# Two gated cross-attention layers with expert FFNs: per-batch queries, scores from row tiles of the array, contiguous inputs and a two-stream second layer

## What was changed

1. **Queries per batch.** `WQ:0`, `KW:0` and their copies are gone. The rows come in five units (`UNITS`: half of batch 0, the other half, then whole batches). For each, ScalarE makes one copy `XT`, TensorE multiplies with the query weights (`Q`), and the queries are copied out rounded (`QR`) and in full (`QT`), on ScalarE but for `QR:0:4`. The keys for the maxima (`KR`) are made on VectorE for each batch, those for the scores (`KH`) once on GpSimd.
2. **Scores from four row tiles.** `S` makes the scores of a batch with four products that each use 32 of the array's rows (L798), into four banks; `SH` adds mask and shift (L805) once the maxima are transposed. The maxima (`SM`) use two of the same four banks. Sums (`SU`) and values (`PV`) are separate stages.
3. **Maxima** are split into two bf16 halves in place, in one operation (`halved`).
4. **Inputs** lie in DRAM as each transfer needs them, in contiguous pieces. All go through SyncE's queue; the first half of batch 0's rows stands first. The gates come with the weights, and tanh is made from an exponential, with the rest on VectorE (`TH`).
5. **GpSimd** takes over `C4`, `KH:0`, `WD`, one `PX` and a memset.
6. **Orders.** All four batches' attention now stands ahead of nearly all of `UP0` and `DN`; `UP0:3` to `UP0:11` follow one another on ScalarE.
7. **Layer two in streams.** The router's logits come as 16 more columns of `O:1` (weights `wr1c`, `wowr1`), in scores not yet normalised; the exponential applies the deviation. `UP1`, `SG`, `DN1` and the gates run per tile of 128 rows. The sums stand ahead of the values. Twelve products of zeros (`ID:0:12`) stand between `O:1:1` and `LN:3:0`; those of the start went from six to four, and behind `K:0:0`.

The table's rows are shown by engine below; of it the diff shows one line of each engine.

```diff
--- before.py
+++ after.py
@@ -48,65 +48,75 @@
...
+UNITS = [(0, 0, 2), (0, 2, 2), (1, 0, 4), (2, 0, 4), (3, 0, 4)]
+ENDS = {b: u for u, (b, j, n) in enumerate(UNITS)}
+
...
-        ID:0:6 K:0:0 WQ:0:0 WR:0:0 KW:0:0 LN:0:0 SM:0:0 SM:1:0 SM:2:0 SM:3:0 WR:1:0 V:0:0 NT:0:0 ST:0:0 LN:0:1
...
+        LN:0:0 K:0:0 ID:4:4 Q:0:0 V:0:0 SM:0:0 LN:0:1 SM:1:0 Q:0:1 SM:2:0 LN:0:2 SM:3:0 Q:0:2 NT:0:0 S:0:0
+        SH:0:0 SM:0:1 WR:0:0 SM:1:1 SU:0:0 PV:0:0 SM:2:1 WR:1:0 SM:3:1 LN:0:3 OX:0:0 O:0:0 NT:0:1 S:0:1 SH:0:1
...
+        LS:0:0 LA:0:0 SC:0:0 LS:0:1 K:0:0 M0:0:0 KR:0:0 LA:0:1 LS:0:2 KR:0:1 LA:0:2 SM:0:0 SM:1:0 LS:0:3 SM:2:0
+        SM:3:0 M0:0:1 NM:0:0 TH:0:0 LA:0:3 V:0:0 LS:0:4 SM:0:1 WR:0:0 SM:1:1 WG:0:0 WR:1:0 SM:3:1 SM:2:1 NM:0:1
...
+        def key_rows(eng, b):
+            is_read(eng, PQ, "K", 0)
+            eng.tensor_tensor(KR[:, b, :].rearrange("p (h k) -> p h k", h=H), spread(w("headcol"), 2, SK),
+                              spread(kcol[:, 0, SK * b:SK * b + SK], 1, H), ALU.mult).then_inc(kr_done[b], 1)
...
+            rows(0)
             weights_part(EARLY)
+            rows(1)
             sp.dma_start(mask0[64:96, 0:S], mask_t0[:, 0:S]).then_inc(mask_in[0], 16)
             weights_part(MASKING)
-            sp.dma_start(X[:, TB:2 * TB, :], x_dram[:, TB:2 * TB, :]).then_inc(x_in[1], 16)
+            rows(2)
+            weights_part(PROJECT)
             raw_rows(0)
-            weights_part(PROJECT)
             sp.dma_start(mask0[64:96, S:], mask_t0[:, S:]).then_inc(mask_in[1], 16)
-            sp.dma_start(wup[:], w_up.rearrange("g h f -> h g f")).then_inc(up_in, 16)
-            sp.dma_start(bup[:], b_up).then_inc(up_in, 16)
+            rows(3)
+            sp.dma_start(wup[:].rearrange("p g f -> p (g f)"), w_up).then_inc(up_in, 16)
+            sp.dma_start(bup[:], b_up).then_inc(bup_in, 16)
...
         @block.scalar
         def _(act):
-            act.dma_start(gate_in[:], gates).then_inc(gates_in, 16)
-            act.dma_start(X[:, 0:TB, :], x_dram[:, 0:TB, :]).then_inc(x_in[0], 16)
-            act.preload_act_table_set("exp_and_others")
-            act.wait_ge(gates_in, 16)
-            act.activation(g_tanh[:], gate_in[:], ACT.Tanh).then_inc(tanh_done, 1)
             act.preload_act_table_set("natural_log_exp_and_others")
             act.wait_ge(small_set, 1)
...
+                if name == "GT":
+                    act.wait_ge(w_in[EARLY], 16)
+                    act.activation(e_gate[:], w("gates"), ACT.Exp, scale=2.0).then_inc(gate_exp, 1)
...
+                    act.wait_ge(nb_done[b], 1)
+                    t = column(3, b)
+                    act.activation(p1[:, b, 0:R1], bank[MAX1[b]][:, D:D + R1], ACT.Exp, bias=nb1[:, b:b + 1],
+                                   scale=rstd[:, t:t + 1], accum_out=s1[:, b:b + 1]).then_inc(e1_done[b], 1)
...
+            def queries(u):
+                may_fill(pe, PQ, "Q", u)
+                is_read(pe, TP, "LN", 0, u)
+                fill(PQ)(pe.matmul(bank[PQ][:, 0:128 * UNITS[u][2]], w("wq0"), XT[:, unit_cols(u)], start=True, stop=True))
...
             def scores(b):
 
                 if b == 0:
-                    for k in (ST0, ST1, SM0, SM1):
-                        is_read(pe, k, "KW", 0)
-                is_read(pe, TP, "LN", 0, b)
-                for c in range(NC):
-                    k = ST0 + c % 2
-                    may_fill(pe, k, "ST", 0, b, c)
+                    pe.wait_ge(kh_done, 1)
+                is_read(pe, PQ, "Q", ENDS[b])
+                for k in SCORES:
+                    may_fill(pe, k, "ST", 0, b)
+                for c in EXP_ORDER:
+                    r = slice(32 * c, 32 * c + 32)
+                    pe.matmul(bank[SCORES[c]][:], KH[0][r, 128 * b:128 * b + 128], QT[r, 128 * near_tile(b):128 * near_tile(b) + S], start=True,
+                              stop=False, tile_position=(32 * c, 0))
+
+            def shifts(b):
+                is_read(pe, TP, "NT", 0, b)
+                for c in EXP_ORDER:
                     r = slice(128 * c, 128 * c + 128)
-                    pe.matmul(bank[k][:], KW[:, b, r], XT[:, b % DEPTH, :], start=True, stop=False)
-                    if c == 0:
-                        is_read(pe, TP, "NT", 0, b)
-                    fill(k)(pe.matmul(bank[k][:], w16("shift_rows")[:, r], shift[0][:, b, :], start=False, stop=True))
+                    fill(SCORES[c])(pe.matmul(bank[SCORES[c]][:], w16("shift_rows")[:, r], shift[0][:, b, :], start=False,
+                                              stop=True))
...
+            def shifts1(j):
...
+            def exps_of(layer, b, c):
...
+            def sums(layer, b):
+
...
+                for c in EXP_ORDER:
...
+                        is_read(pe, SCORES[c], "ST", 0, b)
+                    ins = pe.matmul(bank[k][32 * c:32 * c + 32, 0:n], w("ones_blk"), exps_of(layer, b, c),
+                                    start=True, stop=True, tile_position=(0, 32 * c))
+                fill(k)(ins)
...
+            def attend(layer, b):
...
+                pe.matmul(bank[k][:, 0:D], ident, X2B[:, j, :], start=True, stop=False, skip_group_check=True)
+                is_read(pe, TURN1[j], "XT2", j)
+                pe.matmul(bank[k][:, D:D + R1], X2BT[:, j, :], wr1c[:], start=False, stop=False, skip_group_check=True)
+
+            def project1(j):
+
+                k = MAX1[j]
+                is_read(pe, PQ, "WR", 3)
                 is_read(pe, SUM1[j], "PV", 1, j)
-                fill(k)(pe.matmul(bank[k][:, 0:D], AT1[:, j, :], w("wo1"), start=False, stop=True))
+                fill(k)(pe.matmul(bank[k][:, 0:D + R1], AT1[:, j, :], w("wo1", R1), start=False, stop=True,
+                                  skip_group_check=True))
...
+            idles_done = [0]
+
+            def idle_products(k, products):
+
+                before = idles[idles_done[0]][1]
+                idles_done[0] += 1
+                pe.wait_ge(idle_set, 1)
+                if before:
+                    pe.wait_ge(read_out[k], before)
                 for _ in range(products):
                     pe.matmul(bank[k][:], idle[:, 0:128], idle[:], start=True, stop=True)
...
+                if name == "TH":
+                    dve.wait_ge(gate_exp, 1)
+                    link(dve.tensor_scalar(e_gate[:], e_gate[:], 1.0, None, ALU.add))
+                    link(dve.reciprocal(g_tanh[:], e_gate[:]))
+                    dve.tensor_scalar(g_tanh[:], g_tanh[:], -2.0, 1.0, ALU.mult, ALU.add).then_inc(tanh_done, 1)
```

More of the change, by code:

```diff
@@ L115, in bank_uses @@
 def bank_uses(stages):
-    uses = {k: {} for k in range(8)}
+    uses, idles = {k: {} for k in range(8)}, []
     def use(k, *key):
@@ L350, in columns @@
-        def columns(a, b):
-            return slice(column(a, b), column(a, b) + (TB if a < 2 else 1))
         @block.sync
@@ L527, in inverse_sums @@
[L527 to L535 removed]
+                k = TURN1[b] if layer else SU
@@ L930, in down1, with up1 @@
-            def down1(c):
-                first, last = c == down1_order[0], c == down1_order[-1]
+                may_fill(pe, k, "TG", j)
+                pe.wait_ge(g3_done[j], 1)
+                fill(k)(pe.transpose(bank[k][:].bitcast(BF16)[0:3 * R1, 0:128],
+                                     upper(g3[:, j, :, :].rearrange("p a r -> p (a r)")), w16("ident16")))
+            def up1(p, j):
+                if p == 0:
+                    pe.wait_ge(up1_in, 16)
+                    is_read(pe, TURN1[j], "LN", 3, j)
+                k = SCORE1[p % 2]
+                may_fill(pe, k, "UP1", p, j)
+                for i, c in enumerate(PAIRS1[p]):
+                    ins = pe.matmul(bank[k][:, 128 * i:128 * i + 128], wup1[:, 128 * c:128 * c + 128],
+                                    XT1[:, 2, 128 * j:128 * j + 128], start=True, stop=True)
+                fill(k)(ins)
@@ new lines, in spread_gate @@
+            def spread_gate(p, j):
+                k = SUM1[p % 2]
+                may_fill(pe, k, "SG", p, j)
+                is_read(pe, TURN1[j], "TG", j)
+                for i, c in enumerate(PAIRS1[p]):
+                    ins = pe.matmul(bank[k][:, 128 * i:128 * i + 128],
+                                    w16("gate_rows")[0:3 * R1, 128 * c:128 * c + 128],
+                                    gT[0:3 * R1, 128 * j:128 * j + 128], start=True, stop=True)
+                fill(k)(ins)
```

911 lines of the change are left out of this document (467 added, 444 removed).

## The computation

```python
x = x + tanh(g_xattn[0]) * L0_xattn(layernorm(x), ctx, ctx, mask)      # 16 heads of 8, 32 keys a batch
x = x + tanh(g_ffn[0])   * L0_ffn(layernorm(x))                        # 8 experts choose 256 tokens each
x = x + tanh(g_xattn[1]) * L1_xattn(ctx, layernorm(x), mask)           # the same heads, other weights
x = x + tanh(g_ffn[1])   * L1_ffn(layernorm(x))                        # 2 shared, 16 routed experts, top 4

# L0_xattn: q = x Wq^T + bq; k, v of the 32 context rows; softmax(q k / sqrt(8)) v; then Wo, bo
# L0_ffn:   Sm = softmax(x Wr + br); top_k over tokens for each expert;
#           mid = silu(tokens W_up[e // 2] + b_up[e // 2]); y[token] += G * (mid W_down[e] + b_down[e])
# L1_ffn:   gate = top 4 of softmax(x router_w^T); sum of gelu(x up^T) * gate, through down
```

## Where the time went without the edit

| | us |
|---|---|
| median of 3 runs (126.56 to 128.85) | 128.67 |
| the profiled execution's own time | 127.0 |
| its span on core 2, the slowest (the others: 122.4 to 124.3) | 125.2 |
| TensorE, VectorE, ScalarE, GpSimd busy | 109.1, 78.9, 65.7, 10.9 |

### Its profile

One profiled execution on the slowest core, in us unless ns is written; L12 is line 12 of the kernel. 1 busy time (PEld: TensorE's weight loads), 2 busy tenths in 40 slices (PEclk: granted clock), 3 DMA queues, 4 the chain that ended last, 5 costly groups with the idle time before them and its releaser, 6 DMA issues.

```text
span 125.2 us, 1812 instructions; the slowest of 8 cores (122.4 to 125.2 us)
## 1 busy us (share of the span) xinstructions
PE 109.1 (87%) x579; PEld 69.9 (56%) x579; DVE 78.9 (63%) x278; ACT 65.7 (52%) x137; POOL 10.9 (9%) x20
## 2 busy tenths in 40 slices
PE   6604778999999999999999899999968984799991
PEld 2303235454844468545834598877945863565681
DVE  5029768996999498850493797778886025722431
ACT  4401540667256798466965797753872264622210
POOL 2201524920000000000000300000000000000000
PEclk9999999999999999999999999999997798555999
DMA  4999999879100000000000000000000000000001
GB/s 88 200 285 273 318 285 262 216 140 312 46 3 0 0 3 0 0 5 0 0 0 0 3 5 0 0 0 0 0 0 0 5 0 0 3 0 0 0 5 42
DMA packets 7720, 7.82 MB, mean 62 GB/s; under 512 B 662, under 2 KB 6366, under 8 KB 7711
## 3 DMA queue, kind: packets, MB, share of 16 engines
q1 hardware_dynamic: 7039, 7.44, 22.2%
q10 hardware_dynamic: 672, 0.26, 0.9%
HBM read 7.57 MB, written 0.13 MB: 62 GB/s over the span
## 4 chain that ended last, share of the span: by engine, by line
PE 76%; DVE 7%; DMA 6%; ACT 5%; issue 3%; ACTq 0%; DVEq 0%
PE bank L718 12%; PE bank L860 9%; DMA X<-in_x 6%; PE bank L694 5%; PE bank L920 5%; PE bank L755 4%; PE bank L942 4%; PE bank L695 4%; PE bank L848 4%; PE bank L778 3%; PE bank L761 3%; PE bank L775 3%; PE bank L721 3%; PE bank L731 2%; PE bank L671 2%
## 5 line engine op out<-in xcount | busy, mean ns | idle before, releaser
L718 PE MATMUL bank<-XT,KW 128*128 128x512 f32 x32 | 16.7, 604 | 0.0
L1076 DVE TENSOR_REDUCE mx<-bank 128x16 f32<-128x512 f32 x18 | 12.2, 688 | 5.5 <-PE bank L695 5.5
L519 ACT ACTIVATE PT<-bank 128x512 f32<-128x512 f32 x16 | 9.5, 595 | 5.7 <-PE bank L721 5.7
L694 PE MATMUL bank<-KR,XR 128*128 128x512 f32 x18 | 10.3, 590 | 2.3 <-ACT XR L468 1.6
L447 ACT ACT_TABLE_LOAD x9 | 11.5, 1283 | 0.2
L860 PE MATMUL bank<-wdn,MID 128*128 128x256 f32 (+1 forms) x48 | 11.5, 384 | 0.0
L860 PEld LDWEIGHTS bank<-wdn,MID 128*128 128x128 f32 (+1 forms) x48 | 8.8, 190 | 1.6 <-issue 0.5
L1106 DVE TENSOR_TENSOR AT<-bank,AT 128x512 f32<-128x512 f32 (+1 forms) x6 | 3.3, 552 | 10.1 <-ACT AT L535 10.1
L505 ACT ACTIVATE shift<-bank 32x512 bf16<-32x512 bf16 (+1 forms) x6 | 2.8, 475 | 12.5 <-PE bank L704 12.5
L920 PE MATMUL bank<-XT,wup 128*128 128x256 f32 x18 | 8.4, 598 | 0.7 <-ACT PT L607 0.7
L718 PEld LDWEIGHTS bank<-XT,KW 128*128 128x128 f32 x32 | 5.6, 189 | 4.5 <-ACT PT L519 3.0
(11 more groups left out here) (178 smaller groups left out, 222.0 us busy)
## 6 DMA issues: line engine op xcount, KB each, us to landing
XBT<-in_x_t SPq DMA_DIRECT2D x4, 256.0 KB, 9.2
wdn<-in_w_down SPq DMA_DIRECT2D x2, 512.0 KB
X<-in_x SPq DMA_DIRECT2D x3, 256.0 KB, 9.2
wup<-in_w_up SPq DMA_DIRECT2D x1, 682.0 KB, 7.0
W<-in_weights SPq DMA_DIRECT2D x1, 622.5 KB, 9.1
wdn<-in_w_dn SPq DMA_DIRECT2D x1, 576.0 KB, 8.2
wup<-in_w_up SPq DMA_DIRECT2D x1, 576.0 KB, 9.1
W<-in_weights SPq DMA_DIRECT2D x1, 432.0 KB, 8.2
```

The source lines that it names most:

```text
L519: act.activation(PT[:, b % 2, c, :], bank[k][:], ACT.Exp).then_inc(read_out[k], 1)
L694: pe.matmul(bank[k][:], rows, KR[:, at, :], start=True, stop=False)
L718: pe.matmul(bank[k][:], KW[:, b, r], XT[:, b % DEPTH, :], start=True, stop=False)
L1076: dve.tensor_reduce(mx[:, at, :], bank[k][:].rearrange("p (h k) -> p h k", h=H), AX_X, ALU.max)\
```

## Measured

Faster: a run takes 10.1% less time than it did.

| | before | after |
|---|---|---|
| median of the runs, us | 127.86 (10 runs, 126.56 to 129.32) | 114.98 (10 runs, 113.15 to 116.73) |
| ratio, after to before | | 0.899, 95% interval 0.8944 to 0.9036 |
| span by core, profiled execution | 122.4 to 125.2 | 110.2 to 111.1 on six cores, 112.9 and 113.5 on two |

The forecast was 112 with a range of 107 to 119. The sum behind it is a sum of one core's stages, so I read the changed kernel on core 2, one of the six (span 110.6). First the five stretches, cut at the same events as before; the answer to the earlier trace rows. Columns as there: length, busy time of each engine, granted clock, DMA share, GB/s.

What follows compares the result with a forecast made beforehand. TensorE's products were taken to bound the middle, landings the start, latency the end. 18.7 + 42.5 + 22.7 + 9.0 + 14.0 + 2.2 = 109.1, plus 1.8 outside the span, 112.6 on the median's scale: forecast 112, range 107 to 119.

Steps and rivals of the forecast that it cites:

- Start, 18.7: Up to the first transposed maxima: VectorE's list behind batch 1's landing sets the end; 18.7 us, a gain of 3.3.
- slower: Rival: products ahead of layer 0's last projection run at 1.2 GHz; passes 128.7 with 17 us so; chance 0.03.
- Part one, 42.5: First maxima to layer 0's last projection: TensorE's sum of savings and added costs takes 52.0 to 42.5 us.
- Switches: Part one: entering column or row tiles costs 0.43, leaving 0.20; entries rise from 4 to 11, 2.7 us more.
- New waits: Part one: TensorE waits for the exponentials ahead of each batch's sums, 0.7 a batch, 2.8 us more.
- The wait of 2 us at 71: Part one: TensorE's wait for VectorE's late multiplication of batch 3's values goes, 2.0 us less.
- Table loads: Middle: ScalarE sheds five of eleven loads, 1.28 each; gives no time of its own, only cover.
- Part two, 22.7: Layer 0's last projection to the sums Z: TensorE's list grows by 4.5 moved and 0.4 router work; 22.7 us.
- Experts, 14.0: Behind layer 1's projection: VectorE sets the pace, TensorE has 8.8 of products, zeros hold the clock; 14.0 us, before 19.4.
- the rival: At the end the clock stays down, adding 4 to 5 us of products; 116 us in all, chance 0.17.
- VectorE as the bound: Rival: VectorE, 35 of 42.5 us busy in part one, becomes the bound; +4.8, 117 us, chance 0.20.
- Row tiles one after another: Rival: row tiles of the scores don't run beside one another, each group takes 3.44; +8.6, 120.6 us, chance 0.04.

Runs made afterwards that it cites:

- pieces_z: Rows of x in 512-byte pieces again, against startzeros; 114.35 us, start 19.27 against 18.15.
- nozeros: Both groups of products on zeros (four at the start, twelve behind layer 1's projection) left out of the changed kernel; 118.53 us.
- startzeros: Sixteen more products on zeros ahead of the first group of row tiles, against the changed kernel; 113.26 us.
- again: The changed kernel itself, run again with no edit as reference; 115.84 us.
- onetile: All four score products of a group use the same first row tile, against the changed kernel; 128.61 us.
- tables_z: Six more ScalarE table loads in layer 0's attention, against startzeros; 115.07 us, part one 43.95 against 41.70.
- ninezeros: startzeros with GpSimd's bias addition in one operation and nine instead of twelve zeros behind layer 1's projection; 113.73 us.
- twiceup: First product of each of ten pairs of layer 1's products up issued twice, against ninezeros; 115.37 us, experts 17.00 against 14.99.
- oneop_z: GpSimd's bias addition back in its form with one operation, against startzeros; 112.92 us.

## Review

### Why the prediction was right, and where its steps missed

The sign was right and the size within the range, 112 forecast and 114.98 measured. The stages' sum forecast 109.1 for one core, span to its end, and core 2 has 110.6; but some of that agreement is luck, errors that cancel.

- **Start, 18.7 (measured 18.1).** Right in size: from batch 1's landing to the maxima 8.3 was forecast and core 2 takes 8.2, in which VectorE is busy for 7.55. The choice between a landing at 11.1 and one 2 us earlier came out at 9.7, and pieces_z showed that the pieces are why. The cause was only half seen. VectorE's list sets the end only while TensorE's short products are at the full clock. At the level of the kernel before (nozeros) VectorE waits for them, 0.48, 0.61 and 0.81 ahead of its maxima, and the start is 20.7. The forecast has no term for the early rise, which carries 2.5 of the 3.9.
- **The start's clock.** The forecast had it only inside the rival *slower*, with 17 us at half clock, chance 0.03. Its mechanism came, on two to five cores of eight: for 7 us on the two of the profile, and for some 10 on the slowest core on record (an estimate: a mean clock of 0.955 over 114.9 us is 9% of them at half clock). This is the largest miss: 2 to 3 us of the time, of which startzeros gets 2.6 back on the chip of again. The step that failed is the scale: one core's sum and 1.7 on top, as if all cores ran alike.
- **Part one, 42.5 (41.8).** Scores: -8.6 forecast, -9.0 measured (1.07 a group and not 1.29), and onetile shows it is concurrency. Queries as forecast. *Switches* failed: +2.7 forecast, but a separate group costs 0.13 over its 0.86 and 0.14 behind it, and the pair of before had cost 0.63. Sums and values of a batch cost in switches no more now than then. (The prediction's 1.6 for a full drain at "each of the 11 exits" counts seven; eleven would be 2.5.) *New waits*: +2.8 forecast; TensorE is idle for 2.1 of 41.95 against 0.5 of 52 before, and two groups of sums (1.31 and 1.69 on the chain) hold another 1.0, so 2.6. That it fits is partly luck: 0.7 a batch ahead of the sums was forecast, and only those two groups show it; the longest single wait, 1.2 ahead of L773, is for ScalarE's copy of the queries (QR), which the forecast didn't name. *The wait of 2 us at 71* failed: the chain crossed VectorE there, but TensorE was busy for 51.53 of 52.0, so there was at most half a us to win. *Table loads* failed for the new order: "That gives no time of its own" was written of the whole middle, and six more loads cost 2.2 there (tables_z). What they cost in the order of before no run shows. The total is right because the misses lie on both sides.
- **Part two, 22.7 (24.67).** The mis-sized term of the sum. The moved products came as forecast. Not in the sum: the turns of probabilities (TT), between which the chain crosses ScalarE's copy for 0.61 (TAB), and which take 2.25 on the chain for four (L904: 0.66, 0.44, 0.49, 0.66) where each took 0.44 before; VectorE's count (`room`, 0.17 and 0.14 of issue), which was called hidden beneath 19.9 of products and is just late; and the sum of tile 0, whose products take 1.26 where tile 1's take 0.89 (L1002, at 83.40). `K:1`'s product takes 0.46, where the moved "a transpose and a product of 0.65" left some 0.2 for it. Together that is near 2.0.
- **Layer 1's attention, 9.0 (9.11).** Right as a sum; no run tests its terms.
- **Experts, 14.0 (15.0).** The zeros hold the clock: nozeros costs 2.3, where the rival had 4 to 5 and its chance was 0.17. The pace was put down to VectorE, with 8.8 of products on TensorE. VectorE's gates do set when it begins (ninezeros), but behind that TensorE has no gap:

```profile
96.20:108.30 12.10, 11.71 (x93) 9.72 (x90) 6.04 (x27) 5.13 (x13) 0.00 (x0) 1.00 0.01 2
```

The step that failed is TensorE's 8.8: its list takes 11.7 of 12.1. A product of 128 columns takes 0.25 (eight, in 16 passes, 2.00 at 106.31) to 0.28 in most groups, not 0.22, though ten more in twiceup took 0.22 each, and weight loads are busy for 9.72. twiceup confirms the pace: 2.0 of its 2.2 come out at the end.
- **Rivals.** VectorE as the bound (0.20): it was busy for 35.25, forecast 35, of 41.95. The chain crosses it twice, from 27.3 to 32.9 and from 49.9 to 52.9, but TensorE has other work then and waits for it three times, 0.8 in all (L913 0.3, L777 0.3, L786 0.2). So it is near the bound, as forecast, and costs under 1 us; in oneop_z its tiles took 0.4 less without effect. Row tiles one after another (0.04) was priced 8.6; forced, the four groups cost 10.2.

### What to carry to other kernels

A group of four 32-row products in four row tiles costs little more than one product, and splitting groups of tiles costs less than the cover that a group gives to a copy. A time that is the slowest of eight cores wants a look at every core's clock, and products on zeros in the gaps of the start were cheap insurance here: some 0.2 us on a core that wouldn't have fallen, against 2.6 off the median. ScalarE at 63% still hands part of a table load to the path, and a chain that crosses an engine is no idle time of another: read the busy share of the stretch first.

### What was not expected of the hardware

- The clock row reads 1.00 both where a product takes 0.65 and, a few us later, where the same takes 0.39 (nozeros). The kernel before does the same up to 19 us. At a program's start durations tell the level, and not that row.
- Four zeros at 7 us left 37 of 128 cores with a later fall to 1.2 GHz; with none no core of the profile fell in the start (it had not risen before 14 us), and all 32 mean clocks are 0.970 or 0.971, as the fall at the end makes them; with sixteen more, one of 32 fell, and 21 of 264 in all kernels that have them.
- GpSimd's 128x512 addition takes 1.56 with one operation and 0.68 with a second one that multiplies by 1.0.
- VectorE's 128x512 product of two operands in SBUF took 0.66 to 0.69 alone and 1.43 when GpSimd's folding of keys (1.28) ran beside it; four normalised tiles took 1.12 alone, 1.73 and 2.15 beside GpSimd's slow and fast addition. The Trainium skill, SBUF — State Buffer, SBUF: two separate sides, says that VectorE with two inputs in SBUF, or in a mode that uses two ports, and GpSimd exclude one another for a whole instruction, with two inputs only where GpSimd's reads SBUF too. By that rule the step is late by what was left of GpSimd's, and the trace agrees to 0.1: that one ran from 6.94 to 8.22 in the changed kernel, VectorE's from 7.34, and the estimate of 0.88 and 0.66, 1.54, stands against 1.43.
